# The first norm moved out of the placing pass of a graph network, four chunks a turn into layer 1

**Profiler page.** One profiled execution on the slowest core, in us unless ns is written; L12 is line 12 of the kernel. 1 busy time (PEld: TensorE's weight loads), 2 busy tenths in 40 slices (PEclk: granted clock), 3 DMA queues, 4 the chain that ended last, 5 costly groups with the idle time before them and its releaser, 6 DMA issues.

```text
span 2092.5 us, 35467 instructions
## 1 busy us (share of the span) xinstructions
PE 1422.8 (68%) x8172; PEld 1108.1 (53%) x8172; DVE 1489.5 (71%) x4938; ACT 1105.8 (53%) x3023; POOL 1151.3 (55%) x1076
## 2 busy tenths in 40 slices
PE   7666648888888888875555514443333379999998
PEld 3554436666666666664434314443333357777776
DVE  8999957877877878755556555555555448888887
ACT  0788826666666656652333321111111149999998
POOL 2466664444554545327777767777777733333332
PEclk9668759999999989895555555566666689999999
DMA  4588833333333333301111113333333445565563
GB/s 121 196 301 306 307 115 101 99 99 104 106 105 107 101 100 107 95 32 43 45 45 44 45 48 59 60 59 60 59 60 59 77 127 198 200 204 196 197 203 128
DMA packets 134719, 246.68 MB, mean 118 GB/s; under 512 B 33639, under 2 KB 47721, under 8 KB 131734
## 3 DMA queue, kind: packets, MB, share of 16 engines
q1 hardware_dynamic: 94678, 195.17, 27.1%
q0 software_dynamic: 40000, 51.04, 12.1%
HBM read 118.15 MB, written 123.17 MB: 115 GB/s over the span
## 4 chain that ended last, share of the span: by engine, by line
PE 36%; issue 20%; DVE 19%; POOL 14%; ACT 6%; DMA 3%; DVEq 1%; POOLq 0%; ACTq 0%; SPq 0%
PE pb L1571 8%; PE pb L1564 8%; POOL x_tab L768 4%; PE pb L1545 4%; POOL xs_room L811 4%; PE pb L1432 3%; POOL agg_tab L825 3%; DVE a_stat L932 3%; PE pb L1457 3%; PE pb L1557 2%; POOL g L758 2%; DVE ar L925 2%; PE pb L1450 2%; ACT ar L1627 1%; PE pb L1442 1%
## 5 line engine op out<-in xcount | busy, mean ns | idle before, releaser
L711 POOL DMA_INDIRECT xin<-in_x_dram,slots_a x200 | 208.7, 1044 | 268.9 <-issue 232.0
L1545 PE MATMUL pb<-hot,same 128*128 128x128 f32 x800 | 151.4, 376 | 284.9 <-DVE hot L1281 252.9
L1545 PEld LDWEIGHTS pb<-hot,same 128*128 128x128 f32 x800 | 146.9, 288 | 289.1 <-issue 289.1
L811 POOL DMA_INDIRECT xs_room<-x_tab,slots_d x200 | 196.3, 982 | 63.0 <-issue 61.2
L1571 PE MATMUL pb<-w2m,hid_room 128*128 128x128 f32 x1568 | 191.2, 275 | 0.8 <-DVE ar L1317 0.8
L1564 PE MATMUL pb<-agg,w1m 128*128 128x512 f32 x392 | 186.3, 598 | 1.5 <-ACT agg L1855 1.5
L1571 PEld LDWEIGHTS pb<-w2m,hid_room 128*128 128x128 f32 x1568 | 182.9, 192 | 1.5 <-DVE ar L1317 1.0
L825 POOL DMA_INDIRECT agg_tab<-xs_room,e_rows x100 | 157.8, 1578 | 38.6 <-issue 29.9
L1843 ACT COPY xs_room<-pb 128x512 f32<-128x512 f32 x25 | 14.7, 586 | 308.8 <-PE pb L1545 308.8
L1627 ACT ACTIVATE ar<-ar,a_bias,a_rstd 128x128 f32<-128x128 f32 x392 | 160.7, 482 | 0.2 <-DVE a_bias L944 0.2
L1872 ACT ACTIVATE xin<-ar,post_bias,post_rstd 128x128 f32<-128x128 f32 x392 | 160.1, 479 | 0.0
(11 more groups left out here) (227 smaller groups left out, 3896.7 us busy)
## 6 DMA issues: line engine op xcount, KB each, us to landing
g_tab<-same SPq DMA_DIRECT2D x23, 1105.0 KB, 4.3
agg_tab<-same SPq DMA_DIRECT2D x29, 872.0 KB
ax<-in_x_dram SPq DMA_DIRECT2D x98, 256.0 KB, 3.7
x_tab<-ar SPq DMA_DIRECT2D x98, 256.0 KB, 2.1
ar<-agg_tab SPq DMA_DIRECT2D x98, 256.0 KB, 2.9
out_dram<-xin SPq DMA_DIRECT2D x98, 256.0 KB, 2.4
ax<-x_tab SPq DMA_DIRECT2D x50, 256.0 KB, 2.7
ae<-x_tab SPq DMA_DIRECT2D x48, 256.0 KB, 2.7
```

What stands on the lines that cost most here:

```text
L711: gp.indirect_dma_start(out=rows[:, k, j], out_offset=None, in_=x, in_offset=bass.IndirectOffsetOnAxis(ap=slots_a[:, k, j, c:c + 1], axis= ...
L811: gp.indirect_dma_start(out=rows[:, k, j], out_offset=None, in_=x1_tab, in_offset=bass.IndirectOffsetOnAxis(ap=slots_d[:, k, j, c:c + 1], ...
L1545: last = te.matmul(pb[k][0:P, j * D:(j + 1) * D], same4[:, k, i, j * P:(j + 1) * P], msg2[:, 0, i, 0:D], start=(i == 0), stop=(i == U - 1))
```

**Timings so far.**

| | PE | PEld | DVE | ACT | POOL |
|---|---|---|---|---|---|
| busy us, whole span | 1422.8 | 1108.1 | 1489.5 | 1105.8 | 1151.3 |
| busy us, 100 to 200 us (placing) | 66.59 | 52.60 | 95.25 | 87.30 | 62.40 |
| busy us, 600 to 700 us (layer 1) | 85.25 | 65.58 | 79.45 | 65.68 | 50.20 |

**Reference program.**

```python
x = _layernorm(x + gat(x, edge_index, W1, a1, W2, a2))     # 8 heads of 64, then a second attention layer; nodes without edges keep x, elu
x = _layernorm(x + gin(x, edge_attr, W1, b1, W2, b2, eps)) # masked messages, segment sum, two-layer network

# gat_layer: h = x @ W; score = s_src[src] + s_dst[dst]; e = exp(-leaky_relu(score, 0.2))
#            h' = segment_sum(e * h[dst], src) / segment_sum(e, src)
# a node that is no edge's src:  layernorm(x + elu(x))
```

**Patch.** Placing no longer does a chunk of the first norm in each turn: its loads, exponential, sums, statistics, scale and store are gone from it. Layer 1 does four chunks a turn instead of three, and two in its last turn. The low one-hots, which the counting pass makes, are kept for all 100 tiles in the room of `xs_room`, and placing reads them there instead of making them again; what lay in that room early moves to buffers that are used only later. ScalarE makes two of a turn's high one-hots ahead of the cast of the table and two behind it, and TensorE waits for each of them by itself. The zeroing of two tables is paced by the count of a turn instead of by the norm's sum. The read of the table on VectorE is a scalar_tensor_tensor with accumulation instead of a tensor_tensor_reduce. The split of the table stays on GpSimd.

```diff
-        room = {"early": 0, "late": 0}
+        lows = xs_all[:].bitcast(BF16).rearrange("p (t l) -> p t l", l=LO)
...
         def chunks_of(group):
-            return 1 if isinstance(group, int) and group == TURNS - 1 else 3
+            return 2 if isinstance(group, int) and group == TURNS - 1 else U
         def chunk_of(group, i):
-            return group * 3 + (TURNS + i)
+            return group * U + i
...
+        def low_of(tile):
+            return lows[:, ds(tile, 1)].rearrange("p o l -> p (o l)")
...
             def places(t, k, use):          # SyncE
-                sp.wait_ge(a_sum, t + 1)
-                if not isinstance(t, int) or t + 2 < TURNS:
-                    load_a(t + 2, 2 + k)
-                if not isinstance(t, int) or t > 0:
-                    store_first(t - 1, 1 - k)
+                sp.wait_ge(counted, t + 1)
                 if not isinstance(t, int) or t < G2_PARTS:
                     zero_g2(t)
                 zero_agg(t)
...
             def read_run(turn, j, w):       # VectorE
-                v.tensor_tensor_reduce(out=junk[:, j % 2], in0=pb[4 + j][0:P, 0:LO], in1=hot[:, w, j, HI:], scale=1.0, scalar=0.0,
-                                       op0=ALU.mult, op1=ALU.add, accum_out=found[:, j, 0:1]).then_inc(run_used, 1)
+                v.scalar_tensor_tensor(junk[:, j % 2], pb[4 + j][0:P, 0:LO], 1.0, low_of(turn * U + j), ALU.mult, ALU.mult,
+                                       accum_out=found[:, j, 0:1]).then_inc(run_used, 1)
...
             def places(turn, nxt, use):     # VectorE
-                if nxt is not None:
-                    for j in range(U):
-                        low_hots(turn + 1, j, nxt)
                 dve.wait_ge(counted, turn + 1)
                 dve.wait_ge(run_split, turn + 1)
                 run = start_tab.rearrange("p h l -> p (h l)")
                 v.tensor_tensor(run, pb[0][0:HH, :], run, ALU.add).then_inc(run_updated, 1)
-                if not isinstance(turn, int) or turn > 0:
-                    a_bias_of(turn, 1 - w, 3)
-                a_sum_of(turn, w, 2 + w, 3, stored)
...
-                a_stats_of(turn, w, 3)
...
-                a_moments_of(turn, w, 3)
...
             def layer1(turn, k, use):       # VectorE, end of a turn
                 moments(2)
+                sums(3)
                 elu(turn, 3)
+                parts(3)
                 if more:
                     same_keys(turn + 1, 0, turn + 2)
+                moments(3)
+                if more:
                     message(turn + 1, 0)
                     message(turn + 1, 1)
                     mean(turn + 1, 0)
...
             def places(turn, nxt, use):     # TensorE
-                pe.wait_ge(hot_ready, turn + 1)
-                pe.wait_ge(high_ready, turn * U + (U + 2))
                 pe.wait_ge(hot_t_ready, turn + 1)
                 for j in range(U):
+                    pe.wait_ge(high_ready, turn * U + (j + 3))
...
             def places(turn, nxt, use):     # ScalarE
                 if nxt is not None:
+                    high_one(turn + 1, nxt, 0)
+                    high_one(turn + 1, nxt, 1)
                     act.wait_ge(run_updated, turn + 2)
                     cast_run(nxt)
-                    high_ones(turn + 1, nxt)
-                    a_exp_of(turn + 1, 2 + nxt, use + 1, None if isinstance(turn, int) and turn == 0 else turn)
-                if not isinstance(turn, int) or turn > 0:
-                    a_norm_of(turn, 1 - w, 3)
-                a_rstd_of(turn + 1, turn + 1, w, 3)
+                    high_one(turn + 1, nxt, 2)
+                    high_one(turn + 1, nxt, 3)
```

More of the change, by code:

```diff
@@ L32, in build_gnn @@
     WHOLE = N // G
-    assert CHUNKS == WHOLE + 1 and CHUNKS == TURNS + 3 * (TURNS - 1) + 1 and FH * HEADS == 512
+    assert CHUNKS == WHOLE + 1 and CHUNKS == U * (TURNS - 1) + 2 and FH * HEADS == 512
     E_WHOLE = E // G
@@ L60, in build_gnn @@
         xs_all = sb("xs_room", [P, T * D])
-        room = {"early": 0, "late": 0}
+        lows = xs_all[:].bitcast(BF16).rearrange("p (t l) -> p t l", l=LO)
+        xin = sb("xin", [P, 4, U, D])
+        hid_room = sb("hid_room", [128, 2, 2, G])
+        x1s = sb("x1s", [P, 2, U, D])
+        rooms = {"late": [xs_all[:], 0, T * D],
+                 "tables": [xin[:].rearrange("p w u d -> p (w u d)"), 0, 4 * U * D],
+                 "runs": [hid_room[:].rearrange("p w c e -> p (w c e)"), 0, 4 * G],
+                 "weights": [x1s[:].rearrange("p w u d -> p (w u d)"), 0, 2 * U * D]}
         def carve(when, rows, *shape):
             size = math.prod(shape)
[L65 to L68, removed]
+            whole, at, full = rooms[when]
+            rooms[when][1] = at + size
+            assert at + size <= full
+            flat = whole[0:rows, at:at + size]
             names = "abcd"[:len(shape)]
             return flat.rearrange(f"p ({' '.join(names)}) -> p {' '.join(names)}", **dict(zip(names, shape))) if len(shape) > 1 else flat
-        def early(rows, *shape):
-            return carve("early", rows, *shape)
         def late(rows, *shape):
@@ L120, in build_gnn @@
         junk = sb("junk", [P, 2, LO], BF16)
[L121 to L125, removed]
+        deg = carve("tables", HH, 2, LO)
+        cum = carve("tables", HH, 2, LO)
+        start_tab = carve("tables", HH, 2, LO)
+        run16 = carve("runs", HH, 2 * 2 * LO).bitcast(BF16).rearrange("p (w d h l) -> p w d h l", w=2, d=2, h=2)
+        junk2 = carve("tables", P, U * P).bitcast(BF16).rearrange("p (w e) -> p w e", w=2)
         rowsum = sb("rowsum", [HH, 2])
@@ L143, in build_gnn @@
         tables_ready = sem("tables_ready")
-        hot_ready = sem("hot_ready")
         apart_ready = sem("apart_ready")
@@ L178, in build_gnn @@
         wa = sb("wa", [D, 2, HEADS])
-        wa_tmp = early(D, 2, HEADS, FH)
-        w2_tmp = early(128, 2, C2, D)
+        wa_tmp = carve("runs", D, 2, HEADS, FH)
+        w2_tmp = carve("weights", 128, 2, C2, D)
         a1b = sb("a1b", [D, HEADS, 2 * FH])
@@ L214, in build_gnn @@
         slots_c = sb("slots_c", [P, 2, U], I32)
-        xin = sb("xin", [P, 4, U, D])
         xs = xin[:, 0:2]
@@ L241, in build_gnn @@
         rsum = sb("rsum", [P, U, HEADS])
-        hid_room = sb("hid_room", [128, 2, 2, G])
         hp = hid_room[:, 0]
@@ L296, in build_gnn @@
         hex2 = sb("hex2", [P, U, D])
-        x1s = sb("x1s", [P, 2, U, D])
         l2_stat = sb("l2_stat", [P, U, 6])
@@ L464, in load_a @@
                 sp.dma_start(ax[:, i].rearrange(flat), rows_of(x, c)).then_inc(a_loaded[i], 16)
-            load_a(0, 2)
-            load_a(1, 3)
-            for i in range(2):
+            for i in range(U):
                 load_a(chunk_of(0, i), i)
@@ L512, in _ @@
             pipelined(sp, places)
-            load_a(chunk_of(0, 2), 2)
             for j in range(U):
@@ L518, in _ @@
             sp.dma_start(meta_in[:], meta_tab.rearrange("(p t) c -> p t c", t=TS)[:, 0:T]).then_inc(meta_loaded, 16)
-            store_first(TURNS - 1, 0)
             def keep(turn, k, use):
@@ L527, in next_a @@
             def next_a(group, i):
-                sp.wait_ge(a_sum, chunk_of(group, i) - 2)
+                sp.wait_ge(a_sum, chunk_of(group, i) - (U - 1))
                 load_a(chunk_of(group, i), i)
@@ L533, in store_a @@
                 if isinstance(group, int) and chunk_of(group, i) == WHOLE:
-                    sp.wait_ge(a_stored[1 - w][2], 16 * (group // 2 + 1))
+                    sp.wait_ge(a_stored[w][0], 16 * (group // 2 + 2))
                 sp.dma_start(rows_of(x1_tab, chunk_of(group, i)), ar[:, w, i].rearrange(flat)).then_inc(a_stored[w][i], 16)
@@ L539, in layer1_first @@
                 keep(0, 0, 0)
-                for i in range(3):
+                for i in range(U):
                     next_a(1, i)
@@ L775, in _ @@
                 for i in range(4):
-                    pool.wait_ge(a_stored[w][i], 16 * (1 + (TURNS + 1 - w) // 2 - (1 if w == 0 and i in (1, 2) else 0)))
+                    pool.wait_ge(a_stored[w][i], 16 * (1 + (TURNS + 1 - w) // 2 - (1 if w == 0 and i in (2, 3) else 0)))
                     pool.sem_inc(pool_go, 1)
@@ L881, in _ @@
                     v.tensor_scalar(hot[:, 0, j, 0:HI], digits[:, 0:HI], digit[:, 0, ds(turn * U + j, 1)], None, ALU.is_equal)
-                    v.tensor_scalar(hot[:, 0, j, HI:], digits[:], digit[:, 1, ds(turn * U + j, 1)], None,
+                    v.tensor_scalar(low_of(turn * U + j), digits[:], digit[:, 1, ds(turn * U + j, 1)], None,
                                     ALU.is_equal).then_inc(count_hot_ready, 1)
@@ L901, in _ @@
             v.tensor_tensor(start_tab, cum, deg, ALU.subtract).then_inc(tables_ready, 1)
[L903 to L906, removed]
             def rank(turn, j):
@@ L948, in places @@
                 w = 0 if nxt is None else 1 - nxt
-                stored = TURNS // 2 if nxt is None else use - w
-                if nxt is not None:
```

(60 more changed lines are left out.)

3 lines of the change are left out of this document (removed).

**Predicted.** VectorE was taken to bound placing, then GpSimd at about 6.4 us a turn, with layer 1 paying for the moved norm: 2089 - 53 + 34 = 2070 us, between 2046 and 2094.

**Effect.** About level: a run takes 0.37% less time than it did.

The changed kernel takes 2082.64 us (median of 20 runs, 2078.74 to 2085.48) against 2090.34 us for the kernel before beside it: a ratio of 0.9963, 95% interval 0.9954 to 0.9971, that is 7.7 us or 0.37% less. 2070 us was forecast. Where the profiled spans differ (2092.5 and 2082.1 us, 10.4 us), stage by stage.

What follows compares the result with a forecast made beforehand.

Steps and rivals of the forecast that it cites:

- not 53: Placing pass: turn falls from 8.52 to about 6.4 us, so 25 turns give back some 53 us.
- 19 forecast: Whole kernel: 2089 us, less 53 in placing, plus 34 in layer 1, gives 2070 us.
- That placing's turn is VectorE's, because VectorE runs end to end: Placing: VectorE sets the 8.52 us turn; about 3.3 us of its work go, leaving about 5.3 us.
- That GpSimd would then stop the turn at 6.3 to 6.4 us: Placing: GpSimd's scatters, 16.5 us issue time over 18 turns, 1.17 us split and copy make 6.3 us; turn about 6.4.
- That layer 1 pays 1.4 us a turn, 34 us, with VectorE's wait ahead of the second message taking up part of the new work: Layer 1: fourth chunk adds about 2.5 us VectorE work; the 1.34 us hole swallows part, leaving 1.4 us a turn.
- That TensorE's clock might sag with thinner work: Layer 1, rival: holes swallow nothing, full 2.5 us a turn (60 us) and clock sags: 2102 us; slower had 0.14.
- The two mis-sized terms: Placing's saving of some 53 us and layer 1's added cost of 34 us.
- the tenth more per tile that I had allowed: Placing, VectorE: the table read may cost a tenth more per tile.

**Why the prediction was wrong in its size.**

The main cause of the small gain: the placing pass, where GpSimd scatters four tiles of node pairs in each of 25 turns, got 31.6 us shorter and not 53, because GpSimd's own instructions take 7.12 us a turn and not the 6.4 forecast; and layer 1 got 19.6 us longer, since on VectorE the norm's fourth chunk stands ahead of a message that TensorE waits for. The balance is 10 us in the profiles and 7.7 us in the medians, against 19 forecast.

1. *That placing's turn is VectorE's, because VectorE runs end to end.* This step failed, though the saving came. With the making of the low one-hots alone taken out, 0.79 us of VectorE's work a turn, the turn stayed at 8.57 us (8.44 before) and the kernel took 2098 us, not less than before. Before the change the turn was a ring of two engines: the move indices; 0.95 us later the four scatters, 5.0 us; the split (GpSimd's subtraction of the table's 16-bit copy), 1.2 us; VectorE's sum of positions, which ends with the split; the norm's statistics and moments; and the next indices, 1.4 us after the sum. These add up to the 8.5 us of the turn. With the norm's 1/std on ScalarE and its bias moved as well, which alone gave nothing (8.68 us, 2099 us), putting the statistics and moments behind the indices brought the turn to 8.05 us and the kernel to 2079 us, with all of the norm's work still in placing. So order alone gave 0.6 us a turn, and the change as a whole 1.3 us. That the rest came from the norm's work and its stores leaving VectorE's program was not tried by itself; in the reordered kernel VectorE is busy 90 us in 100 and waits for those stores, in the changed kernel it is busy 66. The kept low one-hots gave nothing by themselves. The busy share of 95% misled: part of it was an instruction held up (the four-column sum at 0.59 us, against 0.16 us after). That the split holds the sum is read from their common end, within 0.04 us, in 23 of 25 turns before and in two kernels more; it was not tried by itself. The Trainium skill, page "SBUF — State Buffer", section "SBUF: two separate sides", says of the port pair that VectorE and GpSimd share: "The shared pair is an **exclusive lock**, not a bandwidth split", which a VectorE instruction with two SBUF inputs needs when an instruction of GpSimd reads from SBUF; the sum has two such inputs, and the trace agrees, with 0.59 us for it before the change and 1.30 us with the low one-hots taken out, where it meets the split, and 0.16 us where it doesn't.

2. *That GpSimd would then stop the turn at 6.3 to 6.4 us.* The right engine, but a term was left out: 7.12 us against 6.4, which is 17 us over the 24 turns and the error that cost most. (The other 4 us of the 53: the mean turn before was 8.44 and not 8.52 us, and from first to last there are 24 turns and not 25.) The forecast's sum had four scatters, the gaps of 0.30 us between them (16.5 us over 18 turns, 0.9 a turn, which was right), the split and a copy. It had nothing for the gap ahead of a turn's first scatter. That gap is 1.06 us after the change; before, 0.96 us of it lay behind the end of the move indices, inside the 2.2 us that the profile books as the wait for them. With the split moved from GpSimd to VectorE the changed kernel's turn fell from 7.12 to 6.60 us and the kernel from 2083 to 2071 us, and in the changed kernel's trace no other engine holds GpSimd in a whole turn; so it is GpSimd's program. What comes next, in the kernel with the split moved, is the landing of the scatters.

3. *That layer 1 pays 1.4 us a turn, 34 us, with VectorE's wait ahead of the second message taking up part of the new work.* The mechanism was right, the term was sized too large: it was 0.82 us a turn and 19.6 us. The 2.45 us of new VectorE work met a wait of 1.64 us (the mean over 16 turns; I had read 1.34 off one) and filled 1.5 us of it; the 0.95 us left over fit the turns at a granted clock of 1.00, which went from 24.5 to 25.4 to 25.6 us. With the fourth chunk's statistics and moments put behind the next two messages, these turns were back at 24.5 us, layer 1 at 635.5 us (633.7 before the change) and the kernel at 2065 us, 18 us below the changed kernel; with ScalarE's fourth scaling moved instead, nothing changed (2082 us). So it is VectorE's order and not the added amount that costs.

4. *That TensorE's clock might sag with thinner work.* In the mean hardly: 0.93 before and 0.92 after over layer 1, and in 100 us of placing, where TensorE's work stands closer, 0.73 and 0.86. These are mixtures of the two levels, 1.2 and 2.4 GHz. Turn by turn it did: 12 of 24 turns of layer 1 ran at 0.99 or 1.00, the 2.4 GHz level, before, 4 after, and 14 with the statistics behind the messages. Kernels with an unchanged layer 1 had 12 to 16, so part of this is chance from one execution to the next. What the clock alone cost after the change no run separates.

The two mis-sized terms pulled against each other (21 us too much saved, 14 too much paid), so the time came out within 13 us of the forecast; that is luck, and the change itself was 7.7 us where 19 was forecast.

**What to carry to other kernels.**

When a bound engine is relieved, add up the next engine's turn from start to start, including the gaps that today lie hidden inside its waits; they stay when the wait goes. A busy share near 100% proves no bound: look for a tiny instruction whose duration varies, since it may be waiting inside, and ask what follows it on the way to the next engine. Work that an engine must do anyway belongs behind the result that others wait for; here such an order alone was worth about 18 us of the kernel's time in each of the two stages (in placing against the same kernel with the other order, not against the kernel before).

**What the runs showed of the hardware.**

- VectorE's four-column sum took 0.16 us alone, 0.59 us (median) before the change and up to 1.8 us when it came earlier; wherever it was long it ended with GpSimd's split. A wait of this kind is counted as busy time and appears in no list of waits.
- After the change VectorE's shift of the positions takes 0.43 us (0.15 us before) and ends at 155.79, with the scatter that GpSimd issues from 154.84 to 155.81. In 20 turns it takes 0.29 to 0.43 us, each time ending 0.02 to 0.03 us before a scatter does; in the other 5 it takes 0.17 us:

```profile
155.36 0.43 DVE L950 TENSOR_SCALAR tile_i<-pos_i 128x4 int32<-128x4 int32 x1
```

- The read of the table by scalar_tensor_tensor took 420 ns, the tensor_tensor_reduce that it replaced 419: the tenth more per tile that I had allowed did not come.
- A scatter of 125 node pairs costs GpSimd 0.97 us and a gap of 0.30 us. Between the copy ahead of them and a turn's first scatter pass 1.06 us. A scatter landed after 2.1 us (median) in the changed kernel, at a DMA share of 0.71, and after 6.2 us in the kernel with the statistics behind the indices, at 0.88. The share alone does not order it: 4.6 us at 0.83 in the kernel before, 2.3 us at 0.80 with the 1/std moved.
- A turn of layer 1 before the change takes 24.5 us at a granted TensorE clock of 1.00 and 26.1 us at 0.87; which turns get which differs from execution to execution, and with it the stage, 626 to 634 us for one and the same program of layer 1.
